# Eight-layer kernel: zero products on TensorE added in some places and taken away in others, semaphores cleared before two fixed layers, two orders of work in the third layer moved

### Which function is being tuned?

```python
x = x + ln(L0_attn(ln(x)))   # layer 0: low-rank attention with rotary table, causal
x = x + ln(L0_ffn(ln(x)))    # layer 1: softmax router, 16 experts (top 2) and a shared one
x = x + ln(L1_attn(ln(x)))   # layer 2: gated delta rule, 32 heads, and a dense feed-forward
x = x + ln(L1_ffn(ln(x)))    # layer 3: low-rank update chosen for each token out of 8
x = x + ln(L2_attn(ln(x)))   # layer 4: attention over 256 tokens
x = x + ln(L2_ffn(ln(x)))    # layer 5: sigmoid router, 8 experts (top 2) and 2 shared ones
x = x + ln(L3_attn(ln(x)))   # layer 6: RMS norm, causal attention with biases
x = x + ln(L3_ffn(ln(x)))    # layer 7: as layer 1
```

### Which lines change?

Only `keep_busy` counts, the place of two clearings of semaphores, the order of loads at the delta rule's opening and the place of one rounding move; the computation stays as it is. Layer 5 is entered with no products of zeros behind the transposes and around its router, as layer 1 was. At the opening of the layers other than 1 and 5 the first wait is followed by 10 of them (6 before), and the second by 6 where there is an RMS norm (4 before). The end of each feed-forward has 4 (10 before), that of layer 3 has 3 (8 before). Layer 3 has 25 ahead of the one-hot transposes (18 before), layer 6 has 3 ahead of its projections, both causal attentions have 1 and 2 in the last two heads, and the last group of the delta rule has 3 in place of 2 at each level. Semaphores are cleared at the openings of layers 2 and 4. The dense feed-forward in layer 2 rounds its first weight chunk behind the copies of the transposes, and the delta rule's first large weight load goes behind the small tables.

```diff
--- before.py
+++ after.py
@@ -171,7 +171,7 @@
             core.keep_busy(pe, core.psum[:, 0:BANK], 14)
 
 
-def boundary(core, tag, close=True, open_=True, rms=None, loads=(), warm=True, host=None, act_first=None):
+def boundary(core, tag, close=True, open_=True, rms=None, loads=(), warm=True, host=None, act_first=None, fill=True):
 
 
     nt = core.nt
@@ -275,7 +275,7 @@
                 core.keep_busy(pe, idle, 6)
                 for n in range(n_pow):
                     pe.wait_ge(pow_in, n + 1)
-                    core.keep_busy(pe, idle, 6 if n < n_pow - 1 else 4)
+                    core.keep_busy(pe, idle, (10 if fill else 6) if n < n_pow - 1 else 6 if fill and rms else 4)
                 for n in range(nt):
                     pe.wait_ge(source_ready, n + 1)
                     for k in range(KC):
@@ -449,7 +449,7 @@
                 act.wait_ge(down_ready, j - depth + 1)
             act.copy(like_source(j, part_of(j, HI)), gate_up_of(j)).then_inc(gu_hi, 1)
 
-        rounded = ROUNDED if split else 0
+        rounded = ROUNDED if split and router else 0
 
         def act_first(act):
             if router:
@@ -538,7 +538,7 @@
                                              skip_group_check=True)
                 last.then_inc(down_ready, 1)
 
-            warm = tag != "m1"
+            warm = tag not in ("m1", "m5")
             if warm:
                 core.keep_busy(pe, idle, 1)
             if router:
@@ -560,7 +560,7 @@
                 if j + EARLY < chunks:
                     make_gu(j + EARLY)
                 take_h(j)
-            core.keep_busy(pe, idle, 10)
+            core.keep_busy(pe, idle, 4)
 
         @block.scalar
         def _(act):
@@ -868,6 +868,7 @@
                     last = pe.matmul(tiles(XB, D)[:, t, :], qa[:, t * P:(t + 1) * P], w_qb[:], start=True, stop=True)
                 last.then_inc(q_ready, 1)
             else:
+                core.keep_busy(pe, ps[:, TB + 1, :], 3)
                 with_bias(w_qkv[:, 1], 1, XB, core.xT, TPB, 1).then_inc(k_ready, 1)
                 pe.wait_ge(x_cut, 1)
                 with_bias(w_qkv[:, 0], 0, YB, xqT, NQ, 1).then_inc(q_ready, 1)
@@ -916,6 +917,8 @@
                     core.keep_busy(pe, ps[:, YB, :], 3)
                 if h + 2 < NH:
                     score(h + 2)
+                else:
+                    core.keep_busy(pe, ps[:, YB, :], 1 if h < NH - 1 else 2)
                 pe.wait_ge(probs_ready, h + 1)
                 for m in range(W // P):
                     last = pe.transpose(ps[:, TB + h % 2, m * P:(m + 1) * P], probs[:, h % 2, m * P:(m + 1) * P],
@@ -1252,7 +1255,7 @@
                     pe.matmul(proj[:, n, :], core.xT[:, k, tile(n)], w_sel[:, k, :], start=k == 0, stop=False)
                 last = pe.matmul(proj[:, n, :], ones[:], shift[:], start=False, stop=True)
             last.then_inc(proj_ready, 1)
-            core.keep_busy(pe, idle, 18)
+            core.keep_busy(pe, idle, 25)
             pe.wait_ge(onehot_ready, 1)
             for n in range(NT):
                 last = pe.transpose(trp[0:N, tile(n)], onehot[:, n, :], core.ident[:])
@@ -1279,7 +1282,7 @@
                 pe.matmul(outp[:, n, :], lowT[:, tile(n)], w_dn[:], start=True, stop=False)
                 last = pe.matmul(outp[:, n, :], onehotT[:, tile(n)], bias[:], start=False, stop=True)
             last.then_inc(out_ready, 1)
-            core.keep_busy(pe, spare[:], 8)
+            core.keep_busy(pe, spare[:], 3)
 
         @block.scalar
         def _(act):
@@ -1552,7 +1555,7 @@
              "rest_ready zrest_ready write1_ready o_ready o_sb osq_ready ove_ready oinv_ready "
              "gated_ready yt_ready yt_sb out_ready out_added").split()
     s = {n: st.sem(n) for n in names}
-    block = opening(tables.loads[:1] + [(w[:], core.d["w_head"][0], s["w_in"])] + tables.loads[1:], st)
+    block = opening(tables.loads + [(w[:], core.d["w_head"][0], s["w_in"])], st)
     A = ps([P, 4, BANK])
     L = ps([P, 2, BANK])
     T = ps([P, 2, BANK])
@@ -1708,7 +1711,7 @@
             if g == 0 and lv:
                 core.keep_busy(pe, T[:, 0], 3)
             if g == NG - 1 and lv:
-                core.keep_busy(pe, A[:, 0], 2)
+                core.keep_busy(pe, A[:, 0], 3)
             for q in range(2):
                 pe.wait_ge(s["z_ready"], lower(g, lv, q))
                 if lv == 0 and g:
@@ -2307,12 +2310,12 @@
         load_stream(core)
         opens = {2: ("rms1_w", 1e-5), 6: ("norm_w", 1e-6)}
         for layer in range(first, last):
-            if len(core.spent_semaphores) > 60:
+            if layer in (2, 4,):
                 core.renew_semaphores()
 
             def opening(loads, host, act_first=None, layer=layer):
-                return boundary(core, f"b{layer}", close=layer > first, rms=opens.get(layer), loads=loads, warm=layer != 1,
-                                host=host, act_first=act_first)
+                return boundary(core, f"b{layer}", close=layer > first, rms=opens.get(layer), loads=loads, warm=layer not in (1, 5),
+                                host=host, act_first=act_first, fill=layer not in (1, 5))
 
             if layer == 0:
                 causal_attention(core, "rope", True, opening)
```

### What did one profiled run look like?

The page is one execution under the profiler, slowest core; times in us unless marked ns, Lnnn a source line. Parts: engine busy times, 40 slices in busy tenths (PEclk is TensorE's granted clock), DMA queues, the critical chain, the costliest instruction groups (busy, mean ns, idle before and its releaser), DMA issues. The chain is left out here.

```text
span 818.2 us, 18152 instructions; the slowest of 8 cores (807.5 to 818.2 us)
## 1 busy us (share of the span) xinstructions
PE 758.6 (93%) x7360; PEld 614.0 (75%) x7360; DVE 549.3 (67%) x1350; ACT 359.5 (44%) x790; POOL 112.6 (14%) x98
## 2 busy tenths in 40 slices
PE   8989997989999999999999998779889999979997
PEld 3858994566888888888888865634469999947685
DVE  3758995867786868787777533454368888756433
ACT  3636663243544444444444231521146676545221
POOL 1000002552332323131412000000000000010000
PEclk9999998999999999999999999897999999999999
DMA  2026744011010101010100000320146666210593
GB/s 49 2 53 168 164 115 102 6 55 60 3 60 21 61 21 60 21 61 21 60 21 2 21 21 0 116 64 0 33 156 180 188 178 189 80 55 1 138 265 101
DMA packets 54556, 60.80 MB, mean 74 GB/s; under 512 B 8533, under 2 KB 43978, under 8 KB 54346
## 3 DMA queue, kind: packets, MB, share of 16 engines
q1 hardware_dynamic: 54474, 59.66, 25.4%
HBM read 59.51 MB, written 0.13 MB: 73 GB/s over the span
## 5 line engine op out<-in xcount | busy, mean ns | idle before, releaser
L98 PE MATMUL psum<-blank 128*128 128x512 bf16 x596 | 154.8, 395 | 18.0 <-DVE b_ve L228 9.7
L98 PEld LDWEIGHTS psum<-blank 128*128 128x128 bf16 x596 | 54.8, 102 | 81.3 <-issue 20.4
L270 POOL TENSOR_TENSOR b_rstd<-b_ve,minus_half 128x2 f32<-128x2 f32 (+1 forms) x14 | 9.5, 678 | 416.0 <-DVE b_ve L228 416.0
L517 PE MATMUL psum<-m_x_h,m_w_h 128*128 128x256 f32 x308 | 63.6, 288 | 1.4 <-DVE m_w_l L603 1.4
L517 PE MATMUL psum<-m_x_l,m_w_h 128*128 128x256 f32 x308 | 62.5, 285 | 0.0
L517 PE MATMUL psum<-m_x_h,m_w_l 128*128 128x256 f32 x308 | 62.5, 285 | 0.0
L2115 DVE SCALAR_TENSOR_TENSOR dh_conv<-psum,dh_w,dh_conv 128x255 f32<-128x255 f32 (+2 forms) x144 | 59.3, 471 | 3.0 <-ACT dh_conv L1909 2.4
L587 ACT ACTIVATE m_silu<-psum 128x256 f32<-128x256 f32 (+1 forms) x104 | 36.3, 354 | 42.9 <-PE psum L517 42.5
L517 PEld LDWEIGHTS psum<-m_x_h,m_w_h 128*128 128x128 f32 x308 | 48.6, 194 | 2.9 <-issue 1.9
L517 PEld LDWEIGHTS psum<-m_x_l,m_w_h 128*128 128x128 f32 x308 | 48.6, 194 | 0.0
L517 PEld LDWEIGHTS psum<-m_x_h,m_w_l 128*128 128x128 f32 x308 | 48.4, 194 | 0.0
(11 more groups left out here) (432 smaller groups left out, 1750.4 us busy)
## 6 DMA issues: line engine op xcount, KB each, us to landing
m_w<-in_ffn SPq DMA_DIRECT2D x50, 384.0 KB, 3.4
m_w_all<-in_ffn SPq DMA_DIRECT2D x50, 256.0 KB, 5.0
dh_w<-in_w_head SPq DMA_DIRECT2D x8, 780.0 KB, 5.1
m_w_down<-in_ffn SPq DMA_DIRECT2D x38, 128.0 KB, 4.6
dh_w_gate<-in_w_gatehead SPq DMA_DIRECT2D x8, 384.0 KB, 5.7
dh_w_out<-in_w_ohead SPq DMA_DIRECT2D x8, 384.0 KB, 3.1
df_w<-in_ffn SPq DMA_DIRECT2D x6, 384.0 KB, 8.0
m_w_down<-in_ffn SPq DMA_DIRECT2D x32, 64.0 KB, 4.4
```

The lines of the kernel that those rows point to most:

```text
L98: pe.matmul(bank, self.blank[:, 0:P], self.blank[:], start=True, stop=True)
L270: pool.tensor_tensor(rstd[:, 0, :], ve[:, 0, :], core.minus_half[:, 0:nt], ALU.pow).then_inc(pow_out, 1)
L517: last = pe.matmul(gu[:, j % GUS, g, :], a[:, g * KC + k], b[:, k, :], start=n == 0 and k == 0, stop=n == len(products) - 1 and k == KC - 1)
```

### How long did it take before?

| | before |
|---|---|
| median of 3 runs | 821.65 us (820.96 to 821.72) |
| profiled execution, its own time | 819.99 us |
| span of its slowest core (7) | 818.2 us |
| spans of the 8 cores | 807.5 to 818.2 us |
| mean granted TensorE clock of the cores | 0.981 to 0.996 |
| TensorE busy, products of zeros within it | 758.6 us, 154.8 us (596) |
| VectorE, ScalarE, GpSimd busy | 549.3, 359.5, 112.6 us |

### Did it help?

The edit saved 0.89% of the run time.

The kernel after took 815.61 us (median of 20 runs), the kernel before 823.5 us beside it (median of 20, with the three of the table among them). The ratio is 0.9911, 95% interval 0.9885 to 0.9937: faster by 0.6 to 1.2%, about 7.3 us of 823.5. The ratios here, and the mean spans over runs, are of undisturbed runs alone, so the ratios are not the quotients of the medians.

The account below looks back on a forecast made before the run. TensorE's queue bounds most of the span, but the change acts at layer openings and ends; 5 + 1.2 + 1.6 + 3 + 1 - 1.5 - 2, about 8.3 us, plus another microsecond, against 821.65 gives 812.5 us, range 804 to 819.

Parts of the forecast that it names:

- Ends of layers: Ends of layers 1, 2, 5 and 7: four zero products instead of ten free some 1.3 us each, about 5 us in all.
- Clearings: A clearing costs 1.2 us of TensorE idling; those at layers 3 and 6 go, one at layer 4 comes: 1.2 us net.
- Layer 2's dense part: ScalarE waits 11.17 us for a weight load; with the transposes' copies first, the first products start 1.6 us earlier.
- Layer 3's chain: Seven more zero products close most of a TensorE pause; at the full clock the chain is about 3 us shorter.
- Fuller openings: Openings of layers beyond those priced separately: another microsecond allowed for more zero products there.
- The delta rule's last group: Eight to ten more zero products where the clock is full: a cost of about 2 us.
- Layer 5, entered without zero products: Layer 1, entered so, shows clock 0.50; layer 5 may now lose 1.5 us the same way.
- Layer 6: Fuller openings should give about 1 us, net of the three products put ahead of its projections.

### Why was the prediction right, and where its steps missed?

**The main cause.** The forecast was 812.5 us, 9.1 less than before; 7.3 less was measured (ratio 0.9911). What made the kernel faster is the shorter row of zero products at the end of the feed-forwards. Set to 4 in place of 10 in the kernel before, with nothing else, it gave a ratio of 0.9917 (0.9889 to 0.9946). The mean span of the eight cores over the runs fell by 5.4 us with it (816.2 to 810.7), and by 6.0 with the whole change. The whole rest of the change without the moved clearings gave 1.0006 (0.9978 to 1.0034). A block ends when its last engine ends: with ten products TensorE's queue ran 1.45 us past VectorE's output at the end of layer 2, with four it ends 0.16 us behind it.

**Ends of layers: right.** Forecast: 1.3 us at each of four ends, about 5 in all. With that edit alone the four stretches, each from a layer's last product to the next boundary's first statistics, became 1.24, 1.29, 1.23 and 1.29 us shorter, 5.05 in all, on every core alike. The step was priced by a row of ten zero products in 2.33 us; four take 1.04, so one costs (2.33 - 1.04)/6 = 0.215 us at the full clock. The Trainium skill, "TensorE: Matmul & The Clock Gate", section "Wait — 56ns, not 53.3ns?", has 215.7 ns from start to start for 512 columns at the higher clock; the trace agrees.

**Clearings: right per clearing, 0.75 us in sum.** Forecast: each clearing costs 1.2 us, two go and one comes, 1.2 us net. In the same stretches, the two that went gave 2.36 - 1.18 = 1.18 (end of layer 2) and 2.20 - 1.23 = 0.97 us (end of layer 5), the shorter ends alone against the whole change. The one at layer 4 cost 3.76 - 2.36 = 1.40 us at the end of layer 3. The prediction also let the new clearing take back what five fewer zero products at layer 3's end give, which would set it off a second time; only the net is in its sum. Those fewer products gave nothing at the full clock: the stretch is 2.36 us with 8 of them and with 3, since VectorE ends after either. On core 7 of the kernel before, at the lower clock, the 8 products took 3.08 us and the stretch 3.31.

**Layer 2's dense part: a third of the size.** Forecast: copies that no longer wait behind a weight chunk let the first products start 1.6 us earlier, and all that follows with them. The copies came 1.7 us earlier (5.49 us behind the opening before, 3.82 after, means of the cores) and the first products 1.0 (7.33 and 6.29). But the SiLU of the first chunk came no earlier, at 10.1 us before and 10.2 after: on ScalarE it stands behind the rounding of the second and third chunk, and these now waited for their loads, up to 1.96 us. Opening and loop together became 0.5 us shorter (23.15 to 22.68). A wait was taken away without a look at which would end last in its place.

**Layer 3's chain: right in kind, sized from one core.** Forecast: seven more zero products close a pause of TensorE, the clock stays up, and the chain is 3 us shorter. From the one-hot transposes to the last product the slowest core went from 11.29 to 7.99 us. But before, four of the eight cores already took 8.00 there, at the full clock, and only two had the whole loss; over the eight the chain went from 9.23 to 7.99, and its start came 0.8 us later. A core without the fall gains nothing from a filled pause.

**Layer 4's opening: missed.** "Fuller openings" were to give about a microsecond. On all eight cores the clock fell to 0.50 at the end of layer 3 or in this opening, 20 zero products took up to 7.35 us, and the transposes stood behind them in the queue: 6.50 us behind the boundary in place of 5.58, and still 6.24 in the kernel after with its ends and clearings put back. In that kernel one core shows no fall here; its 20 products took 5.40 us, and its transposes came at 5.58. So zero products that fit a wait at the full clock overran it where the clock was at half.

**Layer 2's opening: missed.** The prediction put the moved load at nothing. The large weights were rounded 2.05 us later, TensorE stood idle for 2.61 to 4.20 us ahead of the first projections, and these ran at 0.50. The three stretches from the opening to the first group's output became 2.05 - 1.96 + 1.82 = 1.9 us longer. With the old order put back into the kernel after, all of it was gone, yet the kernel was no faster (ratio 0.9915 against 0.9911; mean span of the cores over the runs 810.7 against 810.1 us). What makes the cost good behind that layer stays open.

**The costs forecast were too large.** The delta rule's last group was to pay 2 us for its added zero products; it paid 33.32 - 32.45 = 0.87, the same on every kernel that had them. It got eight more, 1.72 us at 0.215 each, so about half of them ran in waits. Layer 5, entered without zero products, was to lose 1.5 us: the clock did fall there on six of eight cores (one before), its first output products came 0.8 us later, and the loop behind them took 0.6 us less, 0.2 in all.

**Layer 6: wrong sign.** It was to gain 1 us and lost 0.3. Before, a stretch at 0.50 began 5.7 to 6.4 us behind the opening on six cores; from its boundary to the next one the layer took 44.74 to 44.99 us on them, and 44.75 on the one core without a fall. So that fall cost 0.25 us at most, while the added products cost about 0.4: with them, seven cores without a fall took 45.11 to 45.14. On the eighth core before, the stretch began 13.5 us behind the opening, and there the layer took 46.39: what a fall costs depends on what runs in it.

**Why the total came near: in part luck.** The ends are the bulk: alone they gave 0.9917, the whole change 0.9911. All other steps together were forecast to add some 4 us, and added nothing that the runs can tell apart from noise. Read as stretches, they even come to a loss of about 2 us: 0.75 (clearings), 0.5 (dense part) and 0.4 (layer 3's chain with its later start) gained; 1.9 (layer 2's opening), 0.9 (the last group), 0.4 (layer 4 as a whole) and 0.2 and 0.3 (layers 5 and 6) lost. So the gains put too high and the costs not seen did not balance the costs put too high. The forecast came near because the ends are most of it, and they are worth 5.4 us by the mean span and about 6.8 by the ratio, where it had 5.

The two profiled executions would have misled: mean spans of the cores 813.1 and 811.2 us, where 19 other runs of the kernel before gave 814.7 to 817.8. Where the programs are the same, the trace of the kernel before is shorter than that of the kernel with only the ends shortened, by 0.9 us in layer 0 (54.4 and 55.3) and by 1.4 in layer 7's loop.

### What carries over to other kernels?

Work that keeps an engine busy is free only while another engine ends later. At a block's end compare when its last product ends with when the last real output is written, and cut the row to that; here that was worth 1.2 to 1.3 us at each of four ends, and it repeated on every core to 0.02 us. Price a cure for a falling clock by how many cores show the fall in the trace and by what the stretch costs there against a core without it, not by the core on the page, and check filler against its wait at the lower clock as well. When a wait is taken away, name the one that ends last in its place.

### What did the runs show of the hardware?

The stretches at clock 0.50 moved between cores and between executions whose program was the same up to that point: in layer 0 one began at 48 to 50 us on cores 0 and 1 of the kernel before, and on cores 0, 2 and 3 of the kernel with only the ends shortened. The Trainium skill, "TensorE: Matmul & The Clock Gate", section "What's actually happening", says that the number of products at the lower clock when a kernel starts varies from run to run; these traces show the like inside a kernel. So a stage's time has a spread of about a microsecond that no edit explains, and a gain of that size in one trace, as that of the kernel after with its old order of loads, is no gain until the times show it.

The loop of layer 7, whose instructions no edit touched, took 37.6 us before, 37.9 after, and 39.0, 39.4 and 38.9 in the three experiments (means of the cores). In the trace before the DMA share was 0.99 from 777 to 798 us, in that loop. What sets it apart was not tried.
